# Taking the token statistics off the path to the projection in a fused attention and expert kernel

## The edit

RMS normalisation is a factor per token, so it commutes with the projection. The projection now takes the raw tokens; the norm's weights are multiplied into the projection's weights once, and the token's factor is applied to the values alone. Queries and keys are normalised per head in any case, so their token's factor drops out, up to the epsilon: the sum over a head gets an addend per token (`excess`), made from the token's mean square. For the global layer the host passes the tokens also in transposed form (`hidden_turned`), loaded by DMA in groups of four tiles into two buffers; the scaling, the transposes and the copy out of PSUM are gone there. The local layer still transposes on TensorE, now the raw tokens, and copies them without a factor. Taking the values is a stage of its own. The first loads are in another order, with semaphores of their own, the step lists of the first four chunks are shorter, and `WARM` is empty.

```diff
--- before.py
+++ after.py
@@ -126,19 +128,19 @@
...
-PREPARE_SMALL = [(1, 'square'), (1, 'sum'), (1, 'invert'), (1, 'refine'), (2, 'scale'), (3, 'turn_tokens'), (3, 'move_tokens'), (4, 'project', 0), (4, 'rotate', 0), (5, 'add'), (5, 'square_heads'), (6, 'sum_heads'), (6, 'invert_heads'), (7, 'normalise'), (7, 'split_heads'), (8, 'pair_parts'), (9, 'turn_parts', 2), (9, 'move_parts', 2), (10, 'turn_parts', 0), (10, 'move_parts', 0)]
-PREPARE_FIRST = [(-0.25, 'square'), (1, 'sum'), (1, 'invert'), (1, 'refine'), (2, 'scale'), (4, 'turn_tokens'), (5.5, 'move_tokens'), (6, 'project', 0), (7, 'rotate', 0), (8, 'project', 1), (9, 'rotate', 1), (9, 'add'), (11.0, 'square_heads'), (12, 'sum_heads'), (14, 'invert_heads'), (14, 'normalise'), (15, 'split_heads'), (16.5, 'pair_parts'), (19, 'turn_parts', 2), (18.5, 'move_parts', 2), (19, 'turn_parts', 0), (19, 'move_parts', 0), (20, 'turn_parts', 1), (20, 'move_parts', 1)]
+PREPARE_SMALL = [(1, 'project', 0), (1, 'rotate', 0), (1, 'add'), (1, 'square'), (1, 'square_heads'), (1.5, 'sum'), (1.5, 'invert'), (2, 'sum_heads'), (2, 'invert_heads'), (2.5, 'refine'), (2.5, 'values', 0), (3, 'normalise'), (3, 'split_heads'), (4, 'pair_parts'), (5, 'turn_parts', 2), (5, 'move_parts', 2), (6, 'turn_parts', 0), (6, 'move_parts', 0)]
+PREPARE_FIRST = [(-0.25, 'square'), (0, 'sum'), (0, 'invert'), (1, 'refine'), (2, 'project', 0), (2, 'rotate', 0), (2, 'values', 0), (3, 'project', 1), (4, 'rotate', 1), (4, 'values', 1), (5, 'add'), (5, 'square_heads'), (6, 'sum_heads'), (7, 'invert_heads'), (8, 'normalise'), (9, 'split_heads'), (10.5, 'pair_parts'), (12, 'turn_parts', 2), (12.5, 'move_parts', 2), (14, 'turn_parts', 0), (14, 'move_parts', 0), (15, 'turn_parts', 1), (15, 'move_parts', 1)]
...
-WARM = {('turn_parts', 3, 2): (7, 0), ('weigh', 37): (6, 1), ('score', 138): (2, 0), ('score', 168): (4, 0), ('score', 177): (3, 0), ('score', 192): (3, 0), ('turn_tokens', 14): (3, 0), ('wo', 35): (3, 0), ('score', 248): (4, 0), ('choose_rank', 3): (9, 0), ('score', 265): (15, 0), ('score', 277): (3, 0), ('wo', 50): (3, 0), ('score', 308): (4, 0), ('wo', 57): (4, 0), ('weigh', 170): (4, 0), ('wo', 59): (7, 0), ('turn_tokens', 17): (10, 0), ('fill_gate', 4): (6, 0), ('turn_parts', 17, 2): (3, 0), ('score', 316): (3, 0), ('score', 4): (3, 0), ('turn_parts', 2, 2): (16, 0), ('weigh', 135): (1, 1), ('weigh', 150): (6, 0)}
+WARM = {}
...
 
-    ROPE = ["cosine", "sine_even", "sine_odd", "values"]
-    NORM = ["head_sum", "head_square", "head_product", "head_scale", "normed"]
-    SUM, SPLITS, PAIRINGS = 4, PARTS, 3
+    ROPE = ["cosine", "sine_even", "sine_odd"]
+    NORM = ["head_sum", "head_excess", "head_square", "head_product", "head_scale", "normed"]
...
 
+            def load_tokens(chunk, k):
+
+                group = group_of(chunk)
+                sp.wait_ge(projected, group_projected(group - 2))
+                sp.dma_start(st["xt"][group % 2][:], st["hidden_turned"][:, group * CN:(group + 1) * CN]
+                             ).then_inc(st["xt_loaded"][group % 2], 16)
+
...
 
-            def scale(chunk, k):
-                pool.wait_ge(summed, SUM * (k + 1))
-                after(pool, xt_turned, k)
-                n = size_of(chunk)
-                pool.tensor_tensor(xn[:, 0:n, :], x[:, tiles_of(chunk), :], rstd[:, 0:n].unsqueeze(2).to_broadcast([P, n, D]),
-                                   ALU.mult).then_inc(xn_ready, 1)
-                issued(xn_ready, k + 1)
...
+                act.wait_ge(norm, norm_value(k, "head_excess"))
                 of = slice(0, size_of(chunk) * QK // HD)
-                act.activation(hi[:, of], hs[:, of], ACT.Ln, bias=st["eps"][:], scale=1.0 / (HD * LIFT ** 2)).then_inc(head_logged, 1)
+                act.activation(hi[:, of], hs[:, of], ACT.Ln, scale=1.0 / (HD * LIFT ** 2)).then_inc(head_logged, 1)
                 act.wait_ge(head_logged, k + 1)
                 act.activation(hi[:, of], hi[:, of], ACT.Exp, scale=-0.5).then_inc(head_inverted, 1)
 
...
                 dve.tensor_reduce(mean[:, of], sq[:, of, :], AX.X, ALU.add).then_inc(summed, 1)
-                if not k:
-                    st["fold"]()
+                dve.wait_ge(summed, SUM * k + 1)
+                dve.tensor_scalar(excess[:, of], mean[:, of], HD * RMS_EPS / D, HD * RMS_EPS ** 2, ALU.mult, ALU.add
+                                  ).then_inc(summed, 1)
...
                                       ALU.mult).then_inc(rope, 1)
+
+            def take_values(chunk, k, h):
+                layer, b, c = chunk
+                n = min(2, size_of(chunk) - 2 * h)
+                tile = c + 2 * h
+                dve.wait_ge(projected, halves_before[k] + h + 1)
                 values = side_projected(chunk, h)[:, 0:n, QK:PROJ]
+                dve.wait_ge(summed, SUM * (k + 1))
+                scale = rstd[:, 2 * h:2 * h + n]
                 if layer:
                     after(dve, values_out, VALUES_SENT * local_number[chunk])
-                    dve.tensor_copy(v_rows[:, 2 * h:2 * h + 2, :], values).then_inc(rope, 1)
+                    dve.tensor_tensor(v_rows[:, 2 * h:2 * h + 2, :], values, scale.unsqueeze(2).to_broadcast([P, n, KV]),
+                                      ALU.mult).then_inc(valued, 1)
                     return
                 if b >= VALUE_BATCHES:
                     dve.wait_ge(weighed, batch_weighed(0, b - VALUE_BATCHES))
                 if 0 < b < VALUE_BATCHES:
                     dve.wait_ge(values_cleared, b)
-                dve.tensor_copy(va[b % VALUE_BATCHES][:, tile:tile + n, :, 0:HD], values.rearrange("p t (g d) -> p t g d", d=HD)
-                                ).then_inc(rope, 1)
+                dve.tensor_tensor(va[b % VALUE_BATCHES][:, tile:tile + n, :, 0:HD], values.rearrange("p t (g d) -> p t g d", d=HD),
+                                  scale.unsqueeze(2).unsqueeze(3).to_broadcast([P, n, GROUPS, HD]), ALU.mult).then_inc(valued, 1)
 
             def sum_heads(chunk, k):
+                n = size_of(chunk)
                 dve.wait_ge(head_squared, k + 1)
-                of, cols = slice(0, size_of(chunk) * QK // HD), slice(0, size_of(chunk) * QK)
+                of, cols = slice(0, n * QK // HD), slice(0, n * QK)
                 dve.tensor_reduce(hs[:, of], heads(sqh[:, cols]), AX.X, ALU.add).then_inc(norm, 1)
+                dve.wait_ge(norm, norm_value(k, "head_sum"))
+                by_token = hs[:, of].rearrange("p (t h) -> p t h", t=n)
+                dve.wait_ge(summed, SUM * k + 2)
+                dve.tensor_tensor(by_token, by_token, excess[:, 0:n].unsqueeze(2).to_broadcast([P, n, QK // HD]), ALU.add
+                                  ).then_inc(norm, 1)
 
             def normalise(chunk, k):
                 dve.wait_ge(head_inverted, k + 1)
                 n = size_of(chunk) * QK // HD
                 cols = slice(0, size_of(chunk) * QK)
-                refine(hi[:, 0:n], hs[:, 0:n], HD, head_spare[:, 0:n], norm, norm_value(k, "head_sum"))
+                refine(hi[:, 0:n], head_spare[:, 0:n], norm, norm_value(k, "head_excess"), HD, dve.tensor_tensor, head_spare[:, 0:n],
+                       hs[:, 0:n])
                 dve.wait_ge(norm, norm_value(k, "head_scale"))
-                dve.tensor_tensor(heads(sqh[:, cols]), heads(roped[:, cols]),
+                dve.wait_ge(roped_ready, k + 1)
+                dve.tensor_tensor(heads(roped[:, cols]), heads(roped[:, cols]),
                                   hi[:, 0:n].unsqueeze(2).to_broadcast([P, n, HD]),
                                   ALU.mult).then_inc(norm, 1)
 
...
 
             def turn_tokens(chunk, k):
                 warm("turn_tokens", k)
-                pe.wait_ge(xn_ready, k + 1)
-                take_side(bank_for[chunk, "turn_tokens"], xt_ready, k + 1)
-                for t in range(size_of(chunk)):
-                    last = pe.transpose(side_tokens(chunk)[:, t * P:(t + 1) * P], xn[:, t, :], ident[:])
+                pe.wait_ge(added, position[0, chunk[1], chunk[2] + CT - 1] + 1)
+                take_side(bank_for[chunk, "turn_tokens"], (xt_ready, local_number[chunk] + 1))
...
 
             def project_tokens(chunk, k, h):
                 warm("project", k, h)
                 if not k:
-                    pe.wait_ge(st["global_loaded"], 16 * GLOBAL_LOADS)
-                if chunk[0] and not local_number[chunk]:
-                    pe.wait_ge(st["local_loaded"], 16 * LOCAL_LOADS)
-                pe.wait_ge(xt_ready, k + 1)
-                take_side(bank_for[chunk, "project", h], rope, rope_value(k, h, "values"))
+                    pe.wait_ge(st["folded"], FOLDS)
+                if chunk[0]:
+                    pe.wait_ge(st["folded"], FOLDS + LOCAL_FOLDS)
+                    pe.wait_ge(xt_ready, local_number[chunk] + 1)
+                else:
+                    pe.wait_ge(st["xt_loaded"][group_of(chunk) % 2], 16 * (group_of(chunk) // 2 + 1))
```

(121 more changed lines are left out.)

40 lines of the change are left out of this document (20 added, 20 removed).

## The computation

```python
x = hidden                                   # 4 x 1024 tokens of 128 f32
x = x + global_latent_attn(rmsnorm(x, norm1_w), g_wq, g_kv_down, g_k_up, g_v_up, g_wo)
x = x + local_gqa_attn(rmsnorm(x, norm2_w), l_wq, l_wk, l_wv, l_wo)
x = layernorm(hidden + x)
x = layernorm(x + ffn(x))                    # shared expert + top 2 of 8 experts

def rmsnorm(x, w):
    return x * rsqrt(mean(x * x, -1) + 1e-6) * w

def global_latent_attn(x, ...):              # local_gqa_attn: wk, wv, and a window of 32
    q, k = x @ wq, (x @ w_kv_down) @ w_k_up  # 16 query heads, 4 key heads, of 8
    v = (x @ w_kv_down) @ w_v_up
    q, k = rope(q), rope(k)
    q, k = qk_norm(q), qk_norm(k)            # y * rsqrt(mean(y * y, -1) + 1e-6), per head
    return softmax(q @ k.T / sqrt(8), causal) @ v @ wo
```

## Where the time went without the edit

| what | before |
|---|---|
| median of three runs | 650.31 us (646.98 to 651.66) |
| profiled execution, and its span | 651.68 us, 649.9 us |
| mean granted clock of TensorE | 0.966 |
| TensorE busy | 571.4 us (88%) |
| VectorE busy | 455.2 us (70%) |
| ScalarE busy | 446.3 us (69%) |
| GpSimd busy | 372.9 us (57%) |
| chain that ended last, by engine | PE 52%, DVE 17%, issue 10%, ACT 9%, POOL 7%, DMA 3% |
| products of zeros (L1259), busy and in the chain | 36.3 us, 3% |
| scaling of tokens (L783) on GpSimd, 18 times | 18.0 us |

### Profiler output for the unedited kernel

One profiled execution on the slowest core, in us unless ns is written; L12 is line 12 of the kernel. 1 busy time (PEld: TensorE's weight loads), 2 busy tenths in 40 slices (PEclk: granted clock), 3 DMA queues, 4 the chain that ended last, 5 costly groups with the idle time before them and its releaser, 6 DMA issues.

```text
span 649.9 us, 17152 instructions
## 1 busy us (share of the span) xinstructions
PE 571.4 (88%) x6461; PEld 330.5 (51%) x6461; DVE 455.2 (70%) x1199; ACT 446.3 (69%) x630; POOL 372.9 (57%) x429
## 2 busy tenths in 40 slices
PE   2688999999999998898999999899989999999861
PEld 1233233243444234443334343345879999999851
DVE  3646567668887578978559889468936758634984
ACT  3666888878878887768877775672557865266654
POOL 3548554745546444644153487752687766777571
PEclk9999999899999999999979997899999989999985
DMA  9534302980000000000000011110043141246334
GB/s 239 199 135 167 102 2 71 320 283 6 3 6 3 2 17 6 18 5 19 18 2 4 4 34 44 35 39 10 6 123 82 54 112 42 76 130 176 132 100 131
DMA packets 56544, 48.01 MB, mean 74 GB/s; under 512 B 27376, under 2 KB 53648, under 8 KB 55808
## 3 DMA queue, kind: packets, MB, share of 16 engines
q1 hardware_dynamic: 45408, 35.64, 19.0%
q0 software_dynamic: 4320, 8.99, 4.1%
q10 hardware_dynamic: 6736, 2.30, 1.4%
HBM read 35.30 MB, written 28.92 MB: 99 GB/s over the span
## 4 chain that ended last, share of the span: by engine, by line
PE 52%; DVE 17%; issue 10%; ACT 9%; POOL 7%; DMA 3%; SPq 1%; ACTq 0%; DVEq 0%; POOLq 0%
PE ps_v L1417 14%; ACT prob L991 8%; PE ps_s L1367 7%; PE ps_gu L1905 6%; PE ps_y L1936 4%; PE ps_v L1411 3%; PE ps_p L1259 3%; PE ps_p L1286 2%; PE ps_gu L1908 2%; POOL prob L877 2%; DVE prob L1172 2%; PE ps_s L1359 2%; DMA chosen_y<-y_rows 1%; PE ps_v L1425 1%; PE ps_s L1434 1%
## 5 line engine op out<-in xcount | busy, mean ns | idle before, releaser
L991 ACT ACTIVATE prob<-ps_s 128x1024 f32<-128x1024 f32 x320 | 308.7, 1024 | 88.1 <-PE ps_s L1367 63.1
L1417 PE MATMUL ps_v<-prob,va 128*32 128x512 f32 x1152 | 156.1, 621 | 4.5 <-POOL prob L877 4.4
L1367 PE MATMUL ps_s<-qs,ks 32*128 32x512 f16 x576 | 100.2, 395 | 22.2 <-ACT prob L991 15.5
L1367 PEld LDWEIGHTS ps_s<-qs,ks 32*128 32x128 f16 x576 | 24.7, 91 | 133.8 <-ACT prob L991 95.4
L1660 POOL DMA_INDIRECT y_rows<-y,to_row x71 | 69.5, 978 | 25.4 <-issue 17.7
L877 POOL TENSOR_SCALAR_AFFINE_SELECT prob<-prob 128x1024 f32<-128x1024 f32 x64 | 68.9, 1096 | 25.0 <-ACT prob L991 24.7
L1905 PE MATMUL ps_gu<-rows_t,expert_weights 128*128 128x128 f32 x568 | 71.0, 279 | 0.3 <-ACT expert_weights L1720 0.3
L1905 PEld LDWEIGHTS ps_gu<-rows_t,expert_weights 128*128 128x128 f32 x568 | 67.9, 196 | 0.5 <-issue 0.5
L1697 ACT ACTIVATE gated<-ps_gu 128x512 f32<-128x512 f32 x46 | 27.3, 596 | 52.9 <-PE ps_gu L1905 35.1
L1936 PE MATMUL ps_y<-weights,hidden_t 128*128 (+1 forms) x364 | 50.6, 283 | 6.8 <-DVE hidden_t L1799 6.8
L1799 DVE TENSOR_TENSOR hidden_t<-ps_gu,gated 128x512 f32<-128x512 f32 x46 | 31.7, 688 | 33.3 <-ACT gated L1697 31.3
(11 more groups left out here) (233 smaller groups left out, 1017.3 us busy)
## 6 DMA issues: line engine op xcount, KB each, us to landing
x_rows<-in_blank SPq DMA_DIRECT2D x8, 2112.0 KB, 13.4
rows<-x_rows SPq DMA_DIRECT2D x72, 66.0 KB
chosen_y<-y_rows SPq DMA_DIRECT2D x8, 512.0 KB, 5.1
weights<-in_weights SPq DMA_DIRECT2D x1, 3456.0 KB, 13.4
vd<-v_rows SPq DMA_DIRECT2D x128, 4.0 KB
out<-result ACTq DMA_DIRECT2D x8, 256.0 KB, 2.3
marked<-in_hidden SPq DMA_DIRECT2D x3, 512.0 KB, 5.5
r_in<-in_hidden SPq DMA_DIRECT2D x6, 256.0 KB, 2.8
```

The source lines that it names most:

```text
L991: act.activation(probs_at(n, 0, SLOT_COLS), scores_at(n, 0, SLOT_COLS), ACT.Exp, scale=HD ** -0.5 / GAIN ** 2).then_inc(exped, 1)
L1367: last = pe.matmul(scores_at(n, j * BANK, BANK).rearrange("p (r q) -> p r q", r=REP), ks[b % QUERY_BATCHES][rows, kt * P:(kt + 1) * P], qs ...
L1417: last = pe.matmul(bank[g * VW:(g + 1) * VW, :, :], va[b % VALUE_BATCHES][:, kt, g, :], probs_at(n + g // 2, g % 2 * BANK, BANK).rearrange ...
```

## Expected

TensorE was taken to bound the kernel once attention runs, ScalarE's exponentials close behind, after a 35 us latency chain. The sum was 650.3 - 6 - 3 - 1, about 640 us; predicted 640.5 us, range 631 to 651.

## Timing with the edit

Run time went up by 1.3%.

| what | before | after |
|---|---|---|
| median | 649.22 us (646.98 to 651.66, 4 runs) | 657.35 us (654.96 to 664.25, 4 runs) |
| ratio | | 1.0134, 95% interval 1.0089 to 1.0179 |
| profiled execution, span | 651.68 us, 649.9 us | 659.5 us, 657.5 us |
| mean granted clock | 0.966 | 0.935 |
| TensorE busy | 571.4 us | 553.3 us |

What follows compares the result with a forecast made beforehand.

Steps and rivals of the forecast that it cites:

- head term: First 35 us, before attention runs: a shorter latency chain over five engines, put at 6 us saved.
- the 1.5 forecast: First projection: needing only its weights and the tokens loaded already turned, it could start some 1.5 us earlier.
- 12 us in the chain of waits: After 60 us: products of zeros hold 6.2 and 4.1 us from 200 and 400, some 2 us between 60 and 200.
- 9 us of clock: After the head: without zeros keeping TensorE busy, three to five further dips of the granted clock, some 9 us lost.
- a gain of 3: After the head: what leaving out the zeros wins, 12 us of chain less some 9 us of clock dips.
- The strongest way to the other side: Zeros earned more than they cost: eight deeper clock dips (27 us) against 22 us of gains, ending at 655 us.
- 1 us behind the head: Global chunks after the head: transposes and copies they lose, mostly run beside the chain, worth 1 us more.

## Review

### Why the prediction was wrong

The forecast was 640.5 us; measured were 657.35 us, a ratio of 1.0134, outside the range and on the other side.

- **The main cause: the tightened step lists.** The profiled span grew by 7.6 us, and 5.8 of them were there at the last exponential; with the old lists 5.0 of these were gone. In the total the lists cost about 1% where the zeros stand in both kernels, and 0.5%, not clear of noise, where they stand in neither. The forecast took the shorter chain of each first chunk as 6 us saved at the head. The chain did get shorter (the turn of the third chunk's parts began at 28.97 instead of 35.01 us), but all engines walk one list of steps in order, and the new lists put the third chunk's statistics and turn, and the fourth chunk's statistics and projection, ahead of the first slots of attention. Of ScalarE's 320 exponentials, the first started at 25.55 us instead of 19.48, the third at 33.11 instead of 27.43, the 16th at 57.17 instead of 49.65, and the lag was 5.8 us at the last one (485.60 against 479.81). Between the eighth and the 16th a part of it is the clock: 0.50 from 40 to 50 us where it was 1.00 before, 0.95 with the old lists in the changed kernel, and 1.00 in the kernel before with its zeros left out. With the step lists of before put back alone the first, third and last started at 19.04, 27.27 and 480.62 us, and the kernel took 654.71 us (1.0087). With all products of zeros put back in both, the old lists took 653.95 us (1.0070, up to 1.0112) and the tight ones 659.07 us (1.0169, from 1.0122). The forecast's head term, 6 us saved, failed in its sign: a lag of 5.8 us came out of the head. A chain's length was counted, and not what waits behind it in the same engine's order. The Trainium skill, in "PSUM — Partial Sum Buffer", "Engine vs sequencer instructions", says of three engines that their "queues are strict FIFO" and that TensorE's products start in program order; the trace agrees, with 7.26 us of idle ScalarE and 7.25 us of idle TensorE ahead of exponentials, scores and a projection that stood behind. Of ScalarE's, the last 2.4 us came when the first scores were done.
- **The loads.** That the first projection would no longer wait for all global weights, and start some 1.5 us earlier, was right in kind: it started at 5.07 us, not 8.42, 3.4 us earlier. But the rotation after it needs the sines, whose load ended at 7.63 us, so it came at 7.71 instead of 9.44 us. The 1.7 us left there are close to the 1.5 forecast by luck, since the forecast did not name the sines.
- **The zeros.** The products of zeros, which TensorE runs between its work at 25 places, were put at 12 us in the chain of waits after 60 us against 9 us of clock that they keep, a gain of 3 from leaving them out. This step failed in its sign too. The chain's 12 us was not a price: with the zeros taken out of the kernel before, and nothing else changed, it took 655.26 us, 1.0091 (1.0052 to 1.0129), by the ratio 5.9 us more. The mean clock from 60 to 480 us went from 0.98 to 0.95 with the change, an estimated 12.6 us of full-speed time (0.03 x 420), where 9 were forecast; and the stretch from 40 to 60 us, at 0.50 and 0.66 where it had been at 1.00, lost another 8.4 us that the forecast did not have. The zeros' time did not come free for other work: TensorE's waits for ScalarE's exponentials, up to 475 us, rose from 15.5 to 25.4 us. In the changed kernel the same zeros put back brought nothing (659.07 us), with the clock at 0.959, and with the old step lists put back as well they brought nothing clear of noise (1.0087 without, 1.0070 with). Their worth hangs on what else the kernel does; why the new data path takes it from them, no run shows.
- **The strongest way to the other side** was named as the clock, 655 us, with 27 us lost against 22 us of gains. The forecast's own gains are 6, 12 and 1, so 19 us, and with them this way ends at 658 us, near the 657.35 measured. That is no proof of its mechanism: with the mean clock brought back by the zeros the loss stayed. An order of steps that costs time was not among the ways named.
- **The work taken away** (transposes, copies, scaling on GpSimd; GpSimd was busy 19.5 us less) was put at 1 us behind the head, and no run shows a gain from it. Where order and zeros were those of before, the kernel still took 1.0070 of the time; where the zeros were left out of both, it took 1.0087 against 1.0091. With order and zeros of before it was 2.0 us ahead at the 16th exponential (47.62 against 49.65), level at the 32nd, and 1.0 us behind at the last (480.83 against 479.81).
- **The parts do not add up to one split.** Leaving out the zeros first costs 0.9%, the new data path and loads then nothing, the tight lists 0.5% (1.0091, 1.0087, 1.0134). In the other order the data path and loads cost 0.7%, the tight lists 1.0%, and leaving out the zeros brings 0.35% back, within the noise (1.0070, 1.0169, 1.0134). Only the lists cost time on both ways; their 1.0% is clear of noise, their 0.5% is not.
- **What stays open** is the 0.7% that the new data path and loads cost with order and zeros of before, some 4.5 us. One piece is seen. From the last exponential to the first turned rows of the experts, the kernel with the new data path, the old lists and all zeros took 9.8 us (480.83 to 490.63) and the changed kernel 9.9 us (485.60 to 495.51), where the kernel before took 7.4 (479.81 to 487.24), and TensorE stands still there amid its products for no reason that the profile shows. The profiled execution with the old lists and all zeros was a long one (659.89 us against a median of 653.95). Its rows, and below them those of the changed kernel:

```profile
483.78 0.55 PE L1451 MATMUL ps_v<-prob,group_ones 128*32 128x64 f32 x30 [1.26 <-issue]
...
488.60 0.45 PE L1451 MATMUL ps_p<-prob,vd 128*32 128x64 f32 x24 [1.85 <-issue]
...
490.63 0.41 PE L1958 MATMUL ps_x<-ident,rows 128*128 128x128 f32 x2 [0.93 <-issue]
```

```profile
489.60 0.51 PE L1451 MATMUL ps_v<-prob,group_ones 128*32 128x64 f32 x26 [2.30 <-issue]
...
495.51 0.41 PE L1958 MATMUL ps_x<-ident,rows 128*128 128x128 f32 x2 [0.88 <-issue]
```

These gaps sum to 4.04 and 3.18 us; before, the two of that stretch were 0.49 and 0.97 us. What makes them was not tried. In the changed kernel a load of 16 KB of instructions stands beside the gap of 2.30 us (the load from 487.15 to 488.11 us, the gap from 487.30 to 489.60 us), which is a hint and not a cause shown. The gaps do not come each time: with only the zeros of the first 35 us put back, the changed kernel took 7.5 us for the same stretch (488.09 to 495.60). The turned tokens' loads (eight of 256 KB), the banks held longer until the values are taken, and the new step lists of the later chunks were not taken apart either.

### What to carry to other kernels

Where several engines walk one list of steps, work that is made shorter should keep its place until the trace shows that what stands behind it gains: here moving preparation ahead of the first consumers cost some 5 us that 450 us of steady work never won back. A filler that shows in the chain of waits isn't a cost until it is taken out alone; here its removal cost 0.9%. And filler tuned to places is a part of the schedule: after the change the same filler at the same places earned nothing, in either order. Whether other places would have earned something was not tried.

### What the runs showed of the hardware

Between executions of one kernel the time went with TensorE's mean granted clock: the kernel before took 645.43 us at 0.977 and 654.88 us at 0.959, the changed one 654.96 us at 0.943 and 664.25 us at 0.930. Between kernels it did not: with all zeros put back the changed kernel's executions had 0.951 to 0.959 and a median of 659.07 us, without them 0.930 to 0.945 and 657.35 us. Which stretches at 1.2 GHz (as the 0.50 of 40 to 50 us) cost time and which do not, no run took apart. Also, small operations on VectorE could take six times as long when they fell under one of GpSimd's. In the run with the third chunk two steps later, VectorE's timeline has

```profile
26.98 1.01 DVE L1050 SCALAR_TENSOR_TENSOR spare<-mean,spare 128x2 f32<-128x2 f32 x1
28.02 0.16 DVE L1050 SCALAR_TENSOR_TENSOR rstd<-spare,rstd 128x2 f32<-128x2 f32 x1
```

while GpSimd masked from 26.88 to 27.97 us:

```profile
26.88 1.09 POOL L893 TENSOR_SCALAR_AFFINE_SELECT prob<-prob 128x1024 f32<-128x1024 f32 x1
```

The Trainium skill, in "SBUF — State Buffer", "Terms", states that the two engines share a pair of ports, held for a whole instruction, and that the loser is blocked. The trace agrees: the operation of 0.16 us ended with GpSimd's, after 1.01 us.
